# A later load of B and a split first Toeplitz load in a convolution and low-rank linear layer

## What was changed

The load of B (b_raw) and the loads of the bias rows, with B's first half again (bias_raw), move in SyncE's order from before the stores and Toeplitz loads of tiles 0 and 1 to behind them. The gate's bias stays early. The Toeplitz load of tile 0's first pair becomes two loads, lags 0 to 3 and lags 4 to 7, each with a semaphore; TensorE does the first four lags of feature 0 after the first of them. The warm-up has three blocks of 4, 4 and 5 matmuls for two of 4 and 6; the new block stands before the wave swap of tile 1.

```diff
-WARM_UP = (4, 6)
+WARM_UP = (4, 4, 5)
...
+        first_half = sem("first_half")
...
                 for p in range(PAIRS):
                     sp.wait_ge(k_out[p], t * 32 + 32)
+                    if isinstance(t, int) and (t, p) == (0, 0):
+                        load_halves()
+                        continue
...
+            def load_halves():
+                half = LENGTH // 2
+                for n, done in ((0, first_half), (half, toep_in[0][0])):
+                    src = bass.AP(scratch.tensor, 1 + n, [[1, P], [KROW, 4], [1, half]])
+                    sp.dma_start(toep[:, 0, 0:2, :, n:n + half].rearrange("p h s n -> p (h s) n"), src)\
+                        .then_inc(done, 16)
...
             sp.dma_start(gate_bias[:], gate_b.partition_broadcast(P)).then_inc(gate_in, 16)
+            sp.wait_ge(pad_out, 16)
+            store_kernels(0)
+            load_toep(0, 0)
+            store_kernels(1)
+            load_toep(1, 1)
             sp.dma_start(b_raw[:], lora_b).then_inc(b_in, 16)
             sp.wait_ge(bias_zeroed, 1)
             sp.dma_start(bias_raw[0:HALF], lora_b[0:HALF]).then_inc(bias_in, 16)
             for row in (HALF, LAST):
                 sp.dma_start(bias_raw[row:row + 1], bias.partition_broadcast(1)).then_inc(bias_in, 16)
-            sp.wait_ge(pad_out, 16)
-            store_kernels(0)
-            load_toep(0, 0)
-            store_kernels(1)
-            load_toep(1, 1)
             load_x(2, 0)
...
+            def feature(t, u, h, lags):
+                for d in lags:
+                    n = (BLOCKS - d) * BATCH
+                    for part, x in ((0, x_hi), (0, x_lo), (1, x_hi)):
+                        mm = pe.matmul(conv[h // 2][:, h % 2, d:BLOCKS], toep[:, u, h, part, d * P:(d + 1) * P],
+                                       x[:, u, h, 0:n], start=(d == 0 and part == 0 and x is x_hi),
+                                       stop=(d == BLOCKS - 1 and part == 1), skip_group_check=True)
+                return mm
...
                 pe.wait_ge(x_lo_set, t + 1)
+                first = isinstance(t, int) and t == 0
+                if first:
+                    pe.wait_ge(first_half, 16)
+                    feature(0, 0, 0, range(BLOCKS // 2))
                 for h in range(HT):
...
+                    mm = feature(t, u, h, range(BLOCKS // 2 if first and h == 0 else 0, BLOCKS))
...
             sum_reach(0)
+            warm_up(WARM_UP[0])
             swap_waves(1, 1)
             sum_waves(1, 1)
-            warm_up(WARM_UP[0])
+            warm_up(WARM_UP[1])
             sum_reach(1)
             sum_squares(1, 1)
-            warm_up(WARM_UP[1])
+            warm_up(WARM_UP[2])
             convolve(0, 0)
```

## What the kernel has to compute

```python
# x: (32, 64, 1024) f32;  length: (32,)
# 1. a state-space convolution along the last axis, for each of the 64 features
mask = (arange(1024) < length[:, None])
u = x * mask[:, None, :]
k = 2 * einsum('hn,hnl->hl', Cs, exp(dtA[:, :, None] * arange(1024))).real
h = irfft(rfft(u, 2048) * rfft(k, 2048))[..., :1024] + u * D[:, None]
h = h * mask[:, None, :]
# 2. a linear layer with a low-rank part, whose rank a gate picks for each row
out = h @ W.T + b
best = argmax(h @ gate_w.T + gate_b)             # one of the ranks 8, 16, 32, 64
r = (8, 16, 32, 64)[best]
return x + out + h @ A[:r].T @ B[:, :r].T
```

## The kernel as it stood

| | |
|---|---|
| time, median of 3 runs | 338.01 us (337.02 to 340.16) |
| profiled execution | 341.2 us, span 339.4 us |
| PE busy | 310.1 us (91%) |
| DVE busy | 215.2 us (63%) |
| ACT busy | 158.8 us (47%) |
| chain that ended last | PE 79%, DVE 13%, DMA 4%, issue 2%, ACT 2% |
| DMA | 65.58 MB, mean 193 GB/s |

### One profiled run, no edit

How to read it: one execution, slowest core, us unless ns; L and a number is a source line. 1 busy time by engine, 2 the same in 40 slices (tenths; PEclk the granted TensorE clock), 3 DMA queues, 4 the chain that set the end, 5 groups by cost and what they waited for, 6 DMA issues and landing times.

```text
span 339.4 us, 8175 instructions
## 1 busy us (share of the span) xinstructions
PE 310.1 (91%) x2908; PEld 233.9 (69%) x2908; DVE 215.2 (63%) x763; ACT 158.8 (47%) x321; POOL 3.7 (1%) x20
## 2 busy tenths in 40 slices
PE   0147998979999999999999999999999999999996
PEld 0024975846868696868777786869686877868664
DVE  7985679886666758576666666674867465433232
ACT  3996498468254444628272644445372422201000
POOL 4000000000000000000000000000000000000000
PEclk9999999997999999999999999999999999999999
DMA  7937956156845757382918375574829192813011
GB/s 261 412 110 242 323 171 253 41 179 230 281 164 184 260 171 273 112 317 85 324 71 277 143 237 204 183 258 143 299 86 350 67 297 94 308 67 124 2 62 62
DMA packets 33201, 65.58 MB, mean 193 GB/s; under 512 B 7386, under 2 KB 9562, under 8 KB 33180
## 3 DMA queue, kind: packets, MB, share of 16 engines
q1 hardware_dynamic: 33180, 65.30, 55.7%
HBM read 55.81 MB, written 8.68 MB: 190 GB/s over the span
## 4 chain that ended last, share of the span: by engine, by line
PE 79%; DVE 13%; DMA 4%; issue 2%; ACT 2%; DVEq 0%; SPq 0%
PE lin L576 48%; PE conv L553 26%; PE lin L597 4%; DVE w_lo L683 2%; DMA toep<-kernels 2%; DMA kernels<-k_parts 1%; ACT w_hi L432 1%; DVE y_lo L1004 1%; PE k_sums L526 1%; DVE y L683 1%; DMA rate<-rates 1%; DVE res L683 1%; PE z_turned L586 1%; DVE ex_p L683 1%; DVE sm_n L683 0%
## 5 line engine op out<-in xcount | busy, mean ns | idle before, releaser
L576 PE MATMUL lin<-w_hi,y_hi 128*128 128x364 f16 x384 | 122.6, 319 | 0.1
L576 PE MATMUL lin<-w_hi,y_lo 128*128 128x364 f16 x384 | 122.4, 319 | 0.0
L576 PE MATMUL lin<-w_lo,y_hi 128*128 128x364 f16 x384 | 122.2, 318 | 0.0
L553 PE MATMUL conv<-x_hi,toep 128*128 128x256 f16 (+7 forms) x1024 | 103.9, 229 | 3.2 <-DMA toep<-kernels 2.2
L553 PE MATMUL conv<-x_lo,toep 128*128 128x256 f16 (+7 forms) x512 | 96.4, 228 | 0.0
L553 PEld LDWEIGHTS conv<-x_hi,toep 128*128 128x128 f16 x1024 | 80.3, 99 | 8.5 <-DVE x_lo L867 4.4
L576 PEld LDWEIGHTS lin<-w_hi,y_lo 128*128 128x128 f16 x384 | 37.4, 97 | 22.4 <-issue 0.3
L683 DVE SCALAR_TENSOR_TENSOR y<-conv,y_scale,mask 128x256 f32<-128x256 f32 x64 | 28.0, 479 | 38.9 <-PE conv L553 38.8
L438 ACT ACTIVATE y_hi<-y 128x1024 f16<-128x1024 f32 x16 | 16.9, 1056 | 76.3 <-DVE y L683 76.3
L576 PEld LDWEIGHTS lin<-w_hi,y_hi 128*128 128x128 f16 x384 | 37.5, 98 | 20.8 <-issue 0.5
L576 PEld LDWEIGHTS lin<-w_lo,y_hi 128*128 128x128 f16 x384 | 37.6, 98 | 20.4 <-issue 0.3
(11 more groups left out here) (158 smaller groups left out, 270.8 us busy)
## 6 DMA issues: line engine op xcount, KB each, us to landing
toep<-kernels SPq DMA_DIRECT2D x32, 1024.0 KB, 8.0
xc<-x_cols SPq DMA_DIRECT2D x16, 512.0 KB, 3.8
res<-x_rows SPq DMA_DIRECT2D x16, 512.0 KB, 9.5
out<-res SPq DMA_DIRECT2D x15, 512.0 KB, 2.8
w_raw<-weights SPq DMA_DIRECT2D x4, 1092.0 KB, 8.4
kernels<-k_parts SPq DMA_DIRECT2D x64, 4.0 KB, 1.4
swapped<-wave SPq DMA_DIRECT2D x24, 32.0 KB, 2.4
b_raw<-lora_b SPq DMA_DIRECT2D x1, 512.0 KB, 15.1
```

What stands on the lines that cost most here:

```text
L553: mm = pe.matmul(conv[h // 2][:, h % 2, d:BLOCKS], toep[:, u, h, part, d * P:(d + 1) * P], x[:, u, h, 0:n], start=(d == 0 and part == 0 an ...
L576: mm = pe.matmul(lin[c][:, 0:CH], first[:, u, k], second[:, k, c * CH:(c + 1) * CH], start=(k == 0 and first is y_hi and second is w_hi), ...
```

## Timing with the edit

Run time went down by 0.96%.

The changed kernel takes 336.31 us (median; 334.86 to 337.05) against 339.91 us (337.02 to 342.15): a ratio of 0.9904 with a 95% interval of 0.9884 to 0.9925, or 3.3 us of 339.91. The profiled execution fell from a span of 339.4 to 334.8 us. That pair shows 4.6 us, more than the medians do, because the profile of before is of an execution of 341.2 us, in the upper part of its spread.

What follows compares the result with a forecast made beforehand. It took the kernel's start to be bound by a chain of store, Toeplitz load and convolution, not a busy engine. Of 4 to 5.5 us gained there it counted about 3.2 kept: 338.0 - 3.2 = 334.8 us, range 332.3 to 337.6.

Steps and rivals of the forecast that it cites:

- The likeliest outcome named: Whole kernel: faster by over 1%, chance 0.52, against 0.40 for within 1% and 0.08 for slower by over 1%.
- this term: First tile's kernel store: with B queued behind both tiles' loads it lands 2.4 us sooner, first Toeplitz load near 21.4.
- the limit on what survives: Second tile's convolution needs its own Toeplitz load, which moves by the store's 2.4 us, perhaps less some tenths.
- The second path: After the second tile's convolution starts: TensorE almost without a gap until 58.45, where it idled 1.01 us; no gain assigned.
- The split Toeplitz load: First tile's load cut in two: four lags of the first feature run under the second half; they took 2.1 us.
- The step that failed: Kernel start taken as a chain: store landing 4.86 us after issue, Toeplitz load 6.11 us, then convolution 5.92 us.
- The added warm-up block: Before the first convolution: the block falls into an idle stretch, 18.85 to 21.36, so it is free.
- a fast clock at the start of the convolution: With the added block, convolution may start at the fast clock: 0.11 us per 256 columns instead of 0.22.
- The sum of the weights' squares: End of the first tile's chain: could come 4 to 5.5 us earlier than 37.80.
- 3.2 us were to be kept: Whole kernel: of the earlier sum of the weights' squares not all survives; about 3.2 us is kept.
- The way to the other side: B's 768 KB, 2 us, delay the third tile's inputs and Toeplitz values, half loads take longer; time 339.5.

## Review

### Why the prediction was right, and which of its terms were not

The forecast was 334.8 us, 3.2 us under the 338.0 us of the three executions it started from, in a range of 332.3 to 337.6. Over 20 executions the kernel before took 339.91 us and the changed one 336.31, a ratio of 0.9904, that is 3.3 us. The size came out as forecast; the level lies 1.5 us higher, with the base 1.9 us higher. The likeliest outcome named, faster by over 1% (0.52), was narrowly missed: 0.96%, with an interval of 0.9884 to 0.9925 around the boundary.

- **Main cause: the small stores no longer stand behind B.** The 768 KB of B and the bias rows were queued ahead of the stores that the first Toeplitz loads wait for. With these loads moved behind, and nothing else changed, the kernel took 335.95 us (ratio 0.9907); with the whole change but these loads put back it took 339.35 us (0.9979, interval 0.9942 to 1.0015). The first store landed 3.4 us earlier, by 20.47 instead of 23.86. The forecast took 2.4 us for this term: the mechanism was right and the size 1 us short. Its own two rows, 4.86 us for this store and 1.4 us for the median of all, give 3.5 us, and it gave no reason to stay below. After the change the queue is nearly quiet between 17 and 20.6 us (37 and 7 GB/s).

- **The Trainium skill on this.** Its page "DMA: Bandwidth & Descriptors", in "Queues, rings and completion order", says that descriptors are consumed in ring order on each engine. The trace fits that: a 4 KB store that takes 1.4 us in the median took 4.86 us behind B.

- **Two paths had to move, not one.** The forecast named the second tile's Toeplitz load as the limit on what survives. For the start of the second tile that was right: in the change and in five variants of the kernel the second tile's convolution began 6.2 us after that load was issued (35.38 - 29.21, 39.45 - 33.25, and so on). In the kernel before TensorE reached that point at 39.44 when the values, issued at 32.92, were due at 39.1: the two were nearly level. Moving B brings both forward, the first tile's load by 3.4 us and the second tile's by 3.7, where the forecast had 2.4 for each.

- **The second path, left without a price.** The second tile's load is not the only way on. Another path runs from the first tile through the sum of the weights' squares and VectorE's split of W to the third tile's input x_lo, for which TensorE idled 1.01 us in the kernel before. The forecast saw that wait and put no price on it. With the warm-up and the split of the change, but B early, the second tile still began at 39.24; yet x_lo came at 54.37 instead of 57.12 and the last y_hi at 310.36 instead of 312.54. So of the 5.1 us between the profiles of before and after, taken in this order, 2.2 come by that path and 2.9 by moving B (310.36 to 307.44). The times show the 2.9 (339.35 to 336.31, 3.0 us) and of the 2.2 nothing clear of noise: 0.9979, and 0.9999 with a longer warm-up alone that brought the sum 2.4 us earlier. The profiles of before are both of executions of 341.2 us; how fast the first tile is in its quicker ones no profile shows.

- **The split Toeplitz load was credited with an overlap and gave none.** With one load of 1 MB in the changed kernel the time was 336.13 us (four executions) and the sum of squares came at 32.20, against 336.31 us and 32.71. The reason: the load is issued at 20.5 us, and its 6.1 us of before end near 26.6; TensorE is in its warm-up until 26.8 there, and until 27.3 with the split. The step that failed held the end of the load, as before, to be what the convolution waits for; once the store had moved, it was the warm-up.

- **The added warm-up block is free, as forecast, and also without effect that was seen.** It ran from 18.71 to 20.58, and the wave swap behind it began at 21.36 as before. With the old two blocks in the changed kernel the time was 334.90 us (four executions, ratio 0.9883, interval 0.9801 to 0.9965). The forecast tied a fast clock at the start of the convolution to the block. The profiled changed kernel had the block and ran its first microsecond at the slow rate; without the block 256 columns cost 0.11 us from the start.

- **The sum and the luck in it.** The sum of the weights' squares was forecast 4 to 5.5 us earlier and came 5.1 us earlier. Of that, 3.2 us were to be kept, a figure without a working: the forecast's own limit, the second tile's load, was to move by 2.4. The store's gain was taken too small (2.4 us for 3.4) and the split's too large (2.1 us, the four lags, for none), so two errors stand against each other. The clock is in the 3.3 us too. At a mean granted clock of 1.000 five executions of the kernel before took 337.0 to 337.6 us and three of the changed one 334.9 to 335.5: 2.2 us. At 0.995 B's place alone makes 2.3 us between the means of six executions with B early and eleven of the changed kernel. The rest goes with lower clocks, 0.990 and less in 14 of 32 recorded executions of before and in none of the 20 of the change. Whether the change brings that about is not shown.

- **The way to the other side** was that B's loads would hold up the third tile. They do: its kernel store, issued at 36.53, landed only at 45.6, 9.1 us later, and its Toeplitz load is issued no earlier than before (45.60, 45.69). That load took 6.2 us, to 51.8, and the third tile's convolution starts without a wait:

```profile
53.99 0.27 PE L556 MATMUL conv<-x_hi,toep 128*128 128x256 f16 x1
```

So it costs nothing, with some 2 us to spare.

### What to carry to other kernels

Look for small transfers on the critical path that share a queue with bulk loads nobody needs yet: the issue-to-landing time of the small one (here 4.86 us instead of 1.4 us, of which 3.4 us were won) gives the price, and moving the bulk load behind it cost nothing here, where its reader was far away. Before a fast path is built through one stage, look at the next stage's own input: if that is due at nearly the same moment, both have to move. Compare times at the same granted clock where the record has it: here 2.2 of the 3.3 us are left. After a first gain, look again at what now ends last; an overlap made for the old wait may be hidden behind something else, here the warm-up.

### What the runs showed of the hardware that was not expected

TensorE ran at two rates. In the kernel before, after an idle gap of 2.19 us, the first 48 matmuls ran at 0.22 us per 256 columns, which is the level of 1.2 GHz, until about 35.9 us, and at 0.11 us, the level of 2.4 GHz, behind that:

```profile
30.27 0.42 PE L553 MATMUL conv<-x_lo,toep 128*128 128x256 f16 x1
30.49 0.60 PE L553 MATMUL conv<-x_hi,toep 128*128 128x256 f16 x2
...
36.27 0.27 PE L553 MATMUL conv<-x_hi,toep 128*128 128x256 f16 x1
36.38 0.27 PE L553 MATMUL conv<-x_lo,toep 128*128 128x256 f16 x1
```

The changed kernel, with no gap, went to 0.11 us at about 28.3 us, and the one with B's loads moved alone was there by 27.5. The Trainium skill, in "TensorE: Matmul & The Clock Gate", Part 1, describes these two rates, the lower for an array that was idle. The traces agree on the rates. In the kernel before, though, the granted clock (the third number from the end) reads 1.00 where the matmuls ran at half rate, so the rate has to be read from the matmuls:

```profile
30.00:36.00 6.00, 5.89 (x49) 5.21 (x49) 0.72 (x3) 0.95 (x2) 0.00 (x0) 1.00 0.68 192
```

Later, near 70 us, TensorE waits 1.96 us for VectorE's z_open. In the changed kernel the granted clock then fell to 0.50 for 73 to 76 us, in the one with B's loads moved alone it stayed at 1.00 (60 to 80 us, same columns):

```profile
60.00:80.00 20.00, 18.05 (x138) 12.38 (x137) 15.30 (x54) 12.65 (x29) 0.00 (x0) 0.91 0.55 189
```

and in the other:

```profile
60.00:80.00 20.00, 18.04 (x162) 13.34 (x161) 16.36 (x56) 12.90 (x30) 0.00 (x0) 1.00 0.62 214
```

Both had the same wait, and only one execution the lower clock behind it; what decides is not shown. Nor is it fixed by the program: the recorded executions of the kernel before have mean granted clocks from 0.985 to 1.000. The last y_hi stood at 307.44 us in the first and at 306.12 us in the second, though its third tile's y_hi had been 0.4 us later (67.08 against 66.71): the stretch at the lower clock cost an estimated 1.7 us, the sum of these two differences.
